# Order of the half-array matrix products in the self-attention of a Perceiver layer: batch by batch, or alternating between the two batches of a tile

## Chip, cores and metric

One core of a Trainium2 chip runs the kernel. The metric is the device time of one execution in microseconds (us). Before the change the median of 3 runs is 921.04 us (920.78 to 921.74).

## What is computed

The reference is one layer of a Perceiver with 8 batches of 64 query rows of width 256, in float32: cross-attention over 1601 context rows, self-attention, and a gated feed-forward part, each behind a layer norm and with a residual. The change touches the self-attention alone:

```
q = einsum('bsd,hpd->bhsp', x, q_w) + q_b      # 16 heads of 64
k, v likewise
scores = einsum('bhqp,bhkp->bhqk', q, k) / sqrt(64)
attn = softmax(scores, axis=2)                 # over the queries
ctx  = einsum('bhqk,bhkp->bqhp', attn, v)
out  = concat(ctx) @ l_w.T + l_b
```

## The kernel before, in words

Each engine has its own instruction list, written out by hand; semaphores order them. A token tile `i` (0 to 3) is 128 rows, that is two batches of 64 rows, called `e` = 0 and 1 in the code. A head pair `t` (0 to 7) is 128 columns.

The cross-attention fills most of the program. Behind it stand, on TensorE's list: the v, q and k projections of the first two tiles (`projection`, through `product`, L966), `self_scores(0)` and `self_scores(1)`, the projections of the other two tiles with transposes of the feed-forward weights between them (L1160), `self_heads(0)`, `self_heads(1)`, `self_scores(2)`, `self_scores(3)`, `project_self(0)` and `(1)` (L966 again), `self_heads(2)`, `self_heads(3)`, `project_self(2)`, two transposes of the next layer norm (L974), `project_self(3)`, and the feed-forward part (L966 and L1341).

`self_scores(i)` (L1263) multiplies, for each batch `e` and head pair `t`, all 128 rows of the keys `kT2` with the 128 query columns of `q2`. It has 64 output rows: batch 0 writes partitions 0 to 63 of a PSUM bank, batch 1 partitions 64 to 127 of the same bank (`SELF_BANK[i] + t // 4`). So each call uses one half of the array's columns. `self_heads(i)` (L1277) multiplies 64 rows of `v2` with 64 rows of `att` (rows 0 to 63 for batch 0, 64 to 127 for batch 1), so each call uses one half of the array's rows, and writes 128 partitions. A chunk `c` is four head pairs of one batch and fills one bank, `HEAD_BANKS[i][c]`. Chunks 0 and 1 are batch 0, chunks 2 and 3 batch 1. For tile 0 the banks are 2, 3, 0, 1. Both products are float32, and the profile shows each call as two weight loads and two matmuls, so 16 calls are 32 matmuls.

The softmax runs on VectorE and ScalarE: `soft_shift(i)` on VectorE waits for `s_filled` (one count at the end of each `self_scores`), takes column maxima (L860) and subtracts them (L864); `soft_exp(i)` is on ScalarE (L579); `soft_norm(i)` on VectorE sums (L869), inverts (L871) and multiplies (L873), and counts `att_ready`, for which `self_heads(i)` waits. The finished chunks leave PSUM in two steps: `heads2_hi` on ScalarE (L603) waits for `c_filled` and copies two halves, `heads2_lo` on VectorE (L881) waits for `c_hi` and subtracts, and counts `c_ready`. `self_scores(2)` waits for `c_ready` 4, `project_self(i)` for `c_ready` 4(i+1). `add_y` (L822) adds the result to the residual, and `transpose_xn` and `xnT_split_lo` (L662) prepare the feed-forward part.

The projections' results are moved by VectorE (v at L894, half of q at L900) and ScalarE (the other half of q at L589, k at L593, counted in `p_act`). The feed-forward weights' transposes leave through ScalarE (L541) and VectorE (L813). The wait in `self_heads(0)` at `c == 2` is for the last k tile's copy, which frees banks 0 and 1.

Of the kernel before, what the change touches and what calls it, by code (L numbers as in the profile page):

```python
# [12 lines left out]
P = 128  # L13
# [4 lines left out]
def perceiver_layer(nc, x, ctx, WQ, WK, WV, WO, bO, q_w, q_b, k_w, k_b, v_w, v_b, l_w, l_b,  # L18
# [8 lines left out]
    NB, SQ, D = x.shape  # L27
# [3 lines left out]
    NT = HD // P  # L31
# [126 lines left out]
    with ExitStack() as es:  # L158
        ps = es.enter_context(nc.psum_tensor("ps", [P, 8, 512], F32))
# [2 lines left out]
        XT = [TP, SC, SC]  # L162
        HEAD_BANKS = [(2, 3, 0, 1), (4, 5, 6, 7), (0, 1, 6, 7), (2, 3, 4, 5)]
        SELF_BANK = [4, 6, 0, 2]
        Y_BANK = [[0, 1, 2, 3], [4, 5, 6, 7], [4, 5, 6, 7]]

        def sem(name):
            return es.enter_context(nc.semaphore(name))
# [30 lines left out]
        p_filled, p_act, p_dve = sem("p_filled"), sem("p_act"), sem("p_dve")  # L199
        s_filled, col_max, s_shifted, s_exp, col_sum, col_inv, att_ready = (  # L200
            sem("s_filled"), sem("col_max"), sem("s_shifted"), sem("s_exp"), sem("col_sum"), sem("col_inv"), sem("att_ready"))
        c_filled, c_hi, c_ready = sem("c_filled"), sem("c_hi"), sem("c_ready")
# [7 lines left out]
        PROJ = [(kind, h, n) for h in range(2) for kind, count in (("v", 4), ("q", NT), ("k", NT)) for n in range(count)]  # L210
# [5 lines left out]
        def act_done(u):  # L216

            return sum(kind in "qk" for kind, _, _ in PROJ[:u + 1])
# [11 lines left out]
        def heads2_piece(i, c, half, part):  # L230

            b, t0, lo = 2 * i + c // 2, (c % 2) * 4, half * DH
            return (heads2[lo:lo + DH, part, t0:t0 + 4, b * SQ:(b + 1) * SQ],
                    ps[lo:lo + DH, HEAD_BANKS[i][c], :].rearrange("p (t n) -> p t n", n=P)[:, :, lo:lo + DH])
# [162 lines left out]
        def _(act):  # L397
# [198 lines left out]
                    wt_split_hi(wt_after(u))  # L596

            def heads2_hi(i):
                for c in range(4):
                    act.wait_ge(c_filled, 4 * i + c + 1)  # L600
                    for half in range(2):
                        dst, src = heads2_piece(i, c, half, 0)
                        ins = act.activation(dst, src, ACT.Copy)  # L603
                    ins.then_inc(c_hi, 1)

            heads2_hi(0)
            heads2_hi(1)
            soft_exp(2)
            soft_exp(3)
            table(ACT.Sqrt, 4)  # L610
            heads2_hi(2)
            ln_sqrt(2, 0)
            ln_sqrt(2, 1)
# [26 lines left out]
        def _(dve):  # L640
# [178 lines left out]
            def add_y(n, i):  # L819

                dve.wait_ge(y_filled, NI * n + i + 1)
                dve.tensor_tensor(xs[:, i, :], ps[:, Y_BANK[n][i], 0:D], xs[:, i, :], ALU.add).then_inc(x_ready, 1)  # L822

# [31 lines left out]
            def soft_shift(i):  # L855

                bank = SELF_BANK[i]
                sc = ps[:, bank:bank + 2, :].rearrange("p c (h q) -> p (c h) q", q=SQ)
# [15 lines left out]
                                  colinv[:, i % 2, :].unsqueeze(2).broadcast_to([P, 2 * NT, SQ]), ALU.mult).then_inc(att_ready, 1)  # L874

            def heads2_lo(i):
                for c in range(4):
                    dve.wait_ge(c_hi, 4 * i + c + 1)
                    for half in range(2):
                        dst, src = heads2_piece(i, c, half, 1)  # L880
                        ins = dve.tensor_tensor(dst, src, heads2_piece(i, c, half, 0)[0].bitcast(F32), ALU.subtract)  # L881
                    ins.then_inc(c_ready, 1)

            dve.wait_ge(vb_loaded, 16)
            for u, (kind, h, n) in enumerate(PROJ):
                if kind == "v":
# [5 lines left out]
                    i, c = 2 * h + n // 2, n % 2  # L892
# [14 lines left out]
                if kind == "q" and h == 1 and n == 3:  # L907
                    soft_norm(0)
            soft_norm(1)
            heads2_lo(0)  # L910
            heads2_lo(1)
            dve.wait_ge(xb_ready, 2 * NI)
            soft_shift(2)
# [3 lines left out]
            add_y(1, 0)  # L917
            add_y(1, 1)
            heads2_lo(2)
            ln_first(2, 0)  # L920
            ln_first(2, 1)
# [39 lines left out]
        def _(pe):  # L961
# [215 lines left out]
            def project(src, w, i, bank):  # L1177

                product(ps[:, bank, 0:D], NT, lambda a, t: src[a][:, t, i * P:(i + 1) * P],
                        lambda a, t: w[:, a, t, :]).then_inc(y_filled, 1)  # L1180

            def project_heads(i):
                pe.wait_ge(hp_ready, i + 1)
                pe.wait_ge(wt_ready, i + 1)
                project(headsP, WOp, i, Y_BANK[0][i])

# [67 lines left out]

            def self_scores(i):

                for e in range(2):
                    lo = e * SQ
                    for t in range(NT):
                        bank = SELF_BANK[i] + t // 4  # L1260
                        if i + e == 0 and t == NT - 1:
                            pe.wait_ge(p_act, act_done(len(PROJ) // 2 - 1))
                        ins = pe.matmul(ps[lo:lo + SQ, bank, (t % 4) * P:(t % 4 + 1) * P],  # L1263
                                        kT2[:, t, i * P + lo:i * P + lo + SQ], q2[:, t, 2 * i + e, :],
                                        start=True, stop=True)
                ins.then_inc(s_filled, 1)

            def self_heads(i):

                pe.wait_ge(att_ready, i + 1)  # L1270
                for c in range(4):
                    e, t0 = c // 2, (c % 2) * 4
                    lo = e * SQ
                    if i == 0 and c == 2:
                        pe.wait_ge(p_act, act_done(len(PROJ) - 1))
                    for t in range(t0, t0 + 4):
                        ins = pe.matmul(ps[:, HEAD_BANKS[i][c], (t - t0) * P:(t - t0 + 1) * P],  # L1277
                                        v2[lo:lo + SQ, i, t * P:(t + 1) * P],
                                        att[lo:lo + SQ, i % 2, 2 * t:2 * t + 2, :].rearrange("p h q -> p (h q)"),
                                        start=True, stop=True)  # L1280
                    ins.then_inc(c_filled, 1)

            def project_self(i):
                project([heads2[:, a, :, :] for a in range(2)], wp[3], i, Y_BANK[1][i])

# [4 lines left out]
            pe.wait_ge(p_dve, dve_done(half - 1))  # L1290
            pe.wait_ge(p_act, act_done(half - 2))
            self_scores(0)
            self_scores(1)
            for u in range(half, len(PROJ)):
                projection(u)
            pe.wait_ge(p_dve, dve_done(len(PROJ) - 1))
            pe.wait_ge(p_act, act_done(len(PROJ) - 3))
            self_heads(0)
            pe.wait_ge(wt_ready, WT_N)
            self_heads(1)  # L1300
            pe.wait_ge(c_ready, 4)
            self_scores(2)
            self_scores(3)
            pe.wait_ge(c_ready, 8)
            project_self(0)
            project_self(1)
            pe.wait_ge(s_shifted, 3)
            self_heads(2)
            pe.wait_ge(s_shifted, 4)
            pe.wait_ge(x_ready, NI + 2)  # L1310
# [22 lines left out]
            def down(u):  # L1333
# [5 lines left out]
                for i in range(2 * h, 2 * h + 2):  # L1339
                    for a, c in ((0, 0), (0, 1), (1, 0)):  # L1340
                        ins = pe.matmul(ps[:, Y_BANK[2][i], 0:D], hTp[:, a, m, i * P:(i + 1) * P], fp[2][:, c, m, :],  # L1341
                                        start=(m == 0 and a + c == 0), stop=(m == NM - 1 and a == 1))
# [41 lines left out]
```

## Time and profile before

| | us |
|---|---|
| median of 3 runs | 921.04 |
| profiled execution: span from first to last instruction | 918.6 |
| difference between the two | 2.4 |
| first `self_scores` pair to the end of the span | 824.84 to 918.6 |

The rows below come from one profiled execution. Times are from the span's start. PE is TensorE's matmul, PEld its weight load, DVE is VectorE, ACT is ScalarE. "PEclk" is the granted TensorE clock as a share of 2.4 GHz; a share of 0.5 is 1.2 GHz. "x64" is a count of instructions; in a view by stretches "(x12)" counts every instruction that is in flight at some moment of the stretch. A bracket such as [0.68 <-PE ps L1263] says that the engine stood idle for 0.68 us before this instruction, and what ended the wait.

### The profile page before, as it was taken

Reading aid. Unit: us, or ns where it says so; the run is one execution under the profiler, and the core shown is the slowest. Engines: PE = TensorE matmul, PEld = TensorE weight load, DVE = VectorE, ACT = ScalarE, POOL = GpSimd, SP = SyncE. Lnnn points to the kernel's source line nnn. Section 1 sums busy time; section 2 is a strip of 40 time slices with the busy share of each in tenths; the row PEclk is TensorE's granted clock in tenths of the full one; section 3 lists DMA queues with packets and bytes.
Section 4 is the critical chain, followed back from the end, with each engine's and each line's share of the span. In section 5 each row is a group of like instructions: output and inputs, shape, how many; then the busy total and the mean of one; then the engine's idle time right before and its main releaser. Section 6 shows DMA issues by size and latency. Waiting matters only on the chain.

```text
span 918.6 us, 16003 instructions
## 1 busy us (share of the span) xinstructions
PE 899.7 (98%) x5978; PEld 842.7 (92%) x5978; DVE 526.5 (57%) x1068; ACT 441.3 (48%) x999; POOL 126.3 (14%) x51
## 2 busy tenths in 40 slices
PE   6999999999999999999999999999999999999988
PEld 5899999999999999999999999999999998888988
DVE  7655555555555555565556555655555555778885
ACT  5544544444444544454445444544454444555552
POOL 6600030002100130004000400040000002380000
PEclk9999999999999999999999999999999999999999
DMA  7100020002000100010002000100004001130000
GB/s 243 74 1 1 1 72 1 1 1 73 0 0 0 71 0 0 0 71 0 0 0 71 0 0 0 39 32 0 0 0 138 1 1 47 58 116 1 2 1 24
DMA packets 14193, 26.17 MB, mean 28 GB/s; under 512 B 2760, under 2 KB 12240, under 8 KB 13136
## 3 DMA queue, kind: packets, MB, share of 16 engines
q1 hardware_dynamic: 11504, 25.18, 7.9%
q10 hardware_dynamic: 2656, 0.53, 0.3%
q8 instruction: 23, 0.38, 0.2%
q14 instruction: 10, 0.08, 0.0%
HBM read 25.18 MB, written 0.52 MB: 28 GB/s over the span
## 4 chain that ended last, share of the span: by engine, by line
PE 93%; DVE 5%; ACT 1%; issue 1%; DMA 0%; DVEq 0%
PE ps L1046 31%; PE ps L1139 21%; PE ps L1141 11%; PE ps L1031 10%; PE ps L966 7%; PE ps L1037 3%; PE ps L1061 3%; PE ps L1021 2%; PE ps L1054 2%; PE ps L1263 1%; PE ps L1341 1%; DVE heads L881 1%; PE ps L1277 1%; DVE xn L657 1%; DVE fp L813 1%
## 5 line engine op out<-in xcount | busy, mean ns | idle before, releaser
L1046 PE MATMUL ps<-ctxT,qp 128*128 128x400 f32 (+1 forms) x1536 | 334.0, 358 | 0.2
L1139 PE MATMUL ps<-ctxs,probsT 128*128 (+2 forms) x832 | 309.5, 409 | 0.0
L1046 PEld LDWEIGHTS ps<-ctxT,qp 128*128 128x128 f32 x1536 | 264.2, 189 | 4.8 <-DVE ctxT L699 1.9
L1141 PE MATMUL ps<-ctxs,probsT 128*128 (+2 forms) x832 | 231.9, 279 | 0.0
L706 DVE TENSOR_TENSOR probsT<-ps,probsT 128x512 fp32r<-128x512 f32 (+1 forms) x256 | 150.2, 588 | 126.6 <-ACT probsT L456 125.5
L1139 PEld LDWEIGHTS ps<-ctxs,probsT 128*128 128x128 f32 (+1 forms) x832 | 156.6, 188 | 29.3
L456 ACT ACTIVATE probsT<-ps 128x512 fp32r<-128x512 f32 (+1 forms) x256 | 132.0, 516 | 86.9 <-PE ps L1031 86.1
L1141 PEld LDWEIGHTS ps<-ctxs,probsT 128*128 128x128 f32 (+1 forms) x832 | 157.3, 189 | 0.0
L1031 PE MATMUL ps<-ident,probs 128*128 128x128 f32 (+1 forms) x832 | 132.8, 273 | 2.2 <-issue 1.2
L1031 PEld LDWEIGHTS ps<-ident,probs 128*128 128x128 f32 (+1 forms) x832 | 102.1, 140 | 11.9 <-issue 1.8
L466 ACT ACTIVATE probs<-ps,negmax 128x1200 f32<-128x1200 f32 x64 | 80.8, 1262 | 61.1 <-DVE negmax L727 61.1
L351 POOL CAST ctxs<-raw 128x3072 f32 (+3 forms) x16 | 25.2, 1575 | 516.7 <-PE ps L1141 501.4
L720 DVE TENSOR_REDUCE rowmax<-ps 128x1 f32<-128x1200 f32 x64 | 89.5, 1398 | 2.2 <-PE ps L1046 2.2
L732 DVE TENSOR_TENSOR rowsum<-expsum 128x1 f32<-128x1 f32 x64 | 15.7, 246 | 112.7 <-ACT probs L468 112.6
L740 DVE SCALAR_TENSOR_TENSOR o_sb<-ps,rinv,o_lo 128x256 f32<-128x256 f32 x64 | 31.0, 484 | 78.9 <-ACT o_lo L475 78.9
L475 ACT ACTIVATE o_lo<-ps,rinv 128x256 f32<-128x256 f32 x64 | 30.4, 475 | 80.3 <-PE ps L1141 79.5
L356 POOL TENSOR_TENSOR ctxs<-raw,ctxs 128x3072 f32 (+3 forms) x16 | 60.3, 3772 | 2.5 <-POOL ctxs L351 1.1
L480 ACT ACTIVATE oT<-ps 128x256 f32<-128x256 f32 x64 | 24.7, 386 | 64.5 <-PE ps L1054 64.5
L699 DVE TENSOR_TENSOR ctxT<-ps,ctxT 128x512 fp32r<-128x512 f32 (+1 forms) x64 | 35.7, 572 | 26.5 <-ACT ctxT L450 26.2
L484 ACT ACTIVATE headsT<-ps 64x64 f32 (+1 forms) x64 | 13.9, 217 | 73.4 <-PE ps L1061 73.4
L450 ACT ACTIVATE ctxT<-ps 128x512 fp32r<-128x512 f32 (+1 forms) x64 | 32.1, 506 | 31.1 <-PE ps L1021 30.3
L1061 PE MATMUL ps<-oT,WVs 128*128 128x128 f32 x256 | 38.9, 274 | 0.4 <-ACT oT L480 0.4
(101 smaller groups left out, 936.4 us busy)
## 6 DMA issues: line engine op xcount, KB each, us to landing
raw<-in_ctx_dram SPq DMA_DIRECT2D x8, 1536.0 KB
WKs<-in_L_xattn_WK_dram SPq DMA_DIRECT2D x4, 256.0 KB, 5.1
WQs<-in_L_xattn_WQ_dram SPq DMA_DIRECT2D x4, 256.0 KB, 6.1
WVs<-in_L_xattn_WV_dram SPq DMA_DIRECT2D x1, 1024.0 KB, 11.9
nat<-in_L_attn_q_w_dram SPq DMA_DIRECT2D x1, 1024.0 KB, 5.4
nat<-in_L_attn_k_w_dram SPq DMA_DIRECT2D x1, 1024.0 KB, 8.0
nat<-in_L_attn_v_w_dram SPq DMA_DIRECT2D x1, 1024.0 KB, 10.3
WOs<-in_L_xattn_WO_dram SPq DMA_DIRECT2D x1, 1024.0 KB, 5.1
```

The lines of the kernel that those rows point to most:

```text
L356: pool.tensor_tensor(ctxs[0:rows, b % 2, j0:j1, 1, :], raw[0:rows, j0:j1, :], ctxs[0:rows, b % 2, j0:j1, 0, :].bitcast(F32), ALU.subtract) ...
L456: act.activation(probsT[0:rows, 0, j0:j1, :].rearrange("p j n -> p (j n)"), ps[0:rows, ring_bank(i), 0:(j1 - j0) * P], ACT.Copy).then_inc( ...
L466: act.activation(probs[:, par, 0:CL].rearrange("p (c n) -> p c n", c=NC - 1), ps[:, SC:SC + NC - 1, 0:CW], ACT.Exp, bias=negmax[:, par:par ...
L699: dve.tensor_tensor(ctxT[:, 1, :, j0 * P:j0 * P + w], src, ctxT[:, 0, :, j0 * P:j0 * P + w].bitcast(F32), ALU.subtract).then_inc(ring_free ...
L706: dve.tensor_tensor(probsT[0:rows, 1, j0:j1, :].rearrange("p j n -> p (j n)"), ps[0:rows, ring_bank(i), 0:(j1 - j0) * P], probsT[0:rows, 0 ...
L720: dve.tensor_reduce(rowmax[:, par, 0:1], ps[:, SC:SC + NC - 1, 0:CW], AX.XY, ALU.max)
L966: ins = pe.matmul(out, left(a, k), right(c, k), start=(k == 0 and a + c == 0), stop=(k == n - 1 and a == 1))
L1031: ins = pe.transpose(ps[0:r, ring_bank(i), c:c + P], probs[:, t % 2, j * P:j * P + r], ident[:])
L1046: ins = pe.matmul(ps[:, SC + n, 0:w], qp[:, a, k, :], ctxT[:, c, k, n * CW:n * CW + w], start=(r == 0), stop=(r == len(order) - 1))
L1061: ins = pe.matmul(ps[:, MISC, 0:P], WVs[:, k, t * P:(t + 1) * P], oT[:, k, :], start=(k == 0), stop=(k == KD - 1))
L1139: pe.matmul(ps[:, ACC, :], probsT[0:r, 0, j, :], ctxs[0:r, b % 2, j, :, :].rearrange("p a d -> p (a d)"), start=(j == 0), stop=False)
L1141: ins = pe.matmul(ps[:, ACC, 0:D], probsT[0:r, 1, j, :], ctxs[0:r, b % 2, j, 0, :], start=False, stop=(j == NJ - 1))
```

## The change

In `self_scores` the loop over batches moves inside the loop over head pairs, so that a call of batch 0 is followed by one of batch 1. In `self_heads` the loop over chunks gives way to head pairs outside and batches inside; the chunks are now completed in the order 0, 2, 1, 3, and ScalarE and VectorE take them in this order (`HEAD_ORDER`). The wait for the last k copy stands ahead of all of `self_heads(0)`. The wait for the first half's last k copy in `self_scores(0)` stays at head pair 7.

```diff
+        HEAD_ORDER = (0, 2, 1, 3)
...
             def heads2_hi(i):
-                for c in range(4):
-                    act.wait_ge(c_filled, 4 * i + c + 1)
+                for n, c in enumerate(HEAD_ORDER):
+                    act.wait_ge(c_filled, 4 * i + n + 1)
...
             def heads2_lo(i):
-                for c in range(4):
-                    dve.wait_ge(c_hi, 4 * i + c + 1)
+                for n, c in enumerate(HEAD_ORDER):
+                    dve.wait_ge(c_hi, 4 * i + n + 1)
...
             def self_scores(i):
-                for e in range(2):
-                    lo = e * SQ
-                    for t in range(NT):
-                        bank = SELF_BANK[i] + t // 4
-                        if i + e == 0 and t == NT - 1:
-                            pe.wait_ge(p_act, act_done(len(PROJ) // 2 - 1))
+                for t in range(NT):
+                    bank = SELF_BANK[i] + t // 4
+                    if i == 0 and t == NT - 1:
+                        pe.wait_ge(p_act, act_done(len(PROJ) // 2 - 1))
+                    for e in range(2):
+                        lo = e * SQ
                         ins = pe.matmul(ps[lo:lo + SQ, bank, (t % 4) * P:(t % 4 + 1) * P],
...
             def self_heads(i):
                 pe.wait_ge(att_ready, i + 1)
-                for c in range(4):
-                    e, t0 = c // 2, (c % 2) * 4
-                    lo = e * SQ
-                    if i == 0 and c == 2:
-                        pe.wait_ge(p_act, act_done(len(PROJ) - 1))
-                    for t in range(t0, t0 + 4):
-                        ins = pe.matmul(ps[:, HEAD_BANKS[i][c], (t - t0) * P:(t - t0 + 1) * P],
+                if i == 0:
+                    pe.wait_ge(p_act, act_done(len(PROJ) - 1))
+                for t in range(NT):
+                    for e in range(2):
+                        lo = e * SQ
+                        ins = pe.matmul(ps[:, HEAD_BANKS[i][2 * e + t // 4], (t % 4) * P:(t % 4 + 1) * P],
                                         v2[lo:lo + SQ, i, t * P:(t + 1) * P],
                                         att[lo:lo + SQ, i % 2, 2 * t:2 * t + 2, :].rearrange("p h q -> p (h q)"),
                                         start=True, stop=True)
-                    ins.then_inc(c_filled, 1)
+                        if t % 4 == 3:
+                            ins.then_inc(c_filled, 1)
```

## Rows read from the trace of the kernel before

**Rows 1.** The chain that ended last, from 824 us on: start, duration, what.

```profile
824.89 5.99 PE ps L1263 x64
...
837.30 0.47 ACT q L589
...
849.79 3.84 PE ps L966 x30
853.63 6.32 PE ps L1277 x64
859.95 6.00 PE ps L1263 x64
865.98 1.24 DVE colmax L860
...
884.16 7.52 PE ps L966 x48
```

**Rows 2.** Timeline of PE, the half-array blocks: start, duration, what.

```profile
824.84 6.05 PE L1263 MATMUL ps<-q,kT 128*64 128x128 f32 x64
853.56 6.39 PE L1277 MATMUL ps<-att,v 64*128 64x128 f32 x64
```

**Rows 3.** Stretches of L1263: length, PE busy (x), PEld busy (x), granted clock, DMA.

```profile
825.00:825.10 0.10, 0.10 (x3) 0.10 (x3) 1.00 0.00 0
825.00:826.08 1.08, 1.08 (x12) 1.08 (x12) 1.00 0.00 0
826.00:826.28 0.28, 0.28 (x6) 0.28 (x5) 1.00 0.00 0
826.00:826.52 0.52, 0.52 (x11) 0.52 (x9) 1.00 0.00 0
```

**Rows 4.** The same for L1277, PE and PEld.

```profile
853.80:853.89 0.09, 0.09 (x3) 0.09 (x3) 1.00 0.00 0
853.80:854.89 1.09, 1.09 (x12) 1.09 (x11) 1.00 0.05 15
855.00:855.10 0.10, 0.10 (x4) 0.10 (x3) 1.00 0.00 0
855.00:855.34 0.34, 0.34 (x9) 0.34 (x8) 1.00 0.00 0
```

**Rows 5.** Timeline of DVE behind the first score block.

```profile
828.19 1.22 DVE L860 TENSOR_REDUCE colmax<-ps 128x16 f32<-128x1024 f32 x1 [3.41 <-PE ps L1263]
...
832.18 1.22 DVE L864 TENSOR_TENSOR att<-ps,colmax 128x1024 f32<-128x1024 f32 x1
833.32 1.28 DVE L894 TENSOR_TENSOR v<-ps,vb_row 128x512 f32<-128x512 f32 x2
835.23 0.69 DVE L894 TENSOR_TENSOR v<-ps,vb_row 128x512 f32<-128x512 f32 x1 [0.63 <-PE ps L966]
836.59 0.69 DVE L894 TENSOR_TENSOR v<-ps,vb_row 128x512 f32<-128x512 f32 x1 [0.67 <-PE ps L966]
```

**Rows 6.** Timeline of ACT around the first block of value products.

```profile
853.66 0.47 ACT L593 ACTIVATE kT<-ps,kb_col 128x256 f32<-128x256 f32 x1 [0.24 <-PE ps L966]
854.75 6.42 ACT L603 ACTIVATE heads<-ps 64x256 fp32r<-64x256 f32 x16 [0.61 <-PE ps L1277]
```

**Rows 7.** Timeline of DVE from the first chunk to the second softmax.

```profile
855.55 7.08 DVE L881 TENSOR_TENSOR heads<-ps,heads 64x256 fp32r<-64x256 f32 x16 [1.83 <-ACT heads L603]
863.31 1.23 DVE L860 TENSOR_REDUCE colmax<-ps 128x16 f32<-128x1024 f32 x1 [0.68 <-PE ps L1263]
...
865.98 1.23 DVE L860 TENSOR_REDUCE colmax<-ps 128x16 f32<-128x1024 f32 x1 [0.18 <-PE ps L1263]
```

**Rows 8.** Stretches: length, busy time of PE, PEld, DVE, ACT, POOL, granted clock, DMA.

```profile
863.30:884.15 20.85, 18.41 (x168) 17.74 (x166) 19.85 (x39) 10.67 (x23) 0.00 (x0) 1.00 0.01 2
...
884.00:886.00 2.00, 1.84 (x14) 1.85 (x15) 1.87 (x6) 0.00 (x0) 0.00 (x0) 0.93 0.00 0
886.00:888.00 2.00, 2.00 (x11) 2.00 (x10) 0.02 (x1) 0.20 (x1) 0.00 (x0) 0.50 0.00 0
888.00:890.00 2.00, 2.00 (x14) 2.00 (x14) 1.40 (x6) 0.20 (x1) 0.00 (x0) 0.72 0.00 0
```

**Rows 9.** Timeline of PE: the wait ahead of the last self-attention projection.

```profile
884.16 4.26 PE L966 MATMUL ps<-wp,heads 128*128 128x256 f32 x24 [2.45 <-DVE heads L881]
```

## The prediction, made before the result was known

> **What bounds the kernel now.** I read the chain of waits first, from the first touched instruction on. It holds four stretches. From 824.84 to 837.30 us it runs on TensorE: the first score block, then v projections. From 837.30 to 849.79 it goes back and forth between ScalarE and VectorE (the q tiles and the feed-forward weights). From 849.79 to 865.98 TensorE again: projections, the first block of value products, the second score block. From 865.98 to 884.16 VectorE: softmax and evacuation; behind that TensorE up to the end [rows 1]. So of the four half-array blocks three stand on the chain (the first two, 5.99 and 6.32 us, and the second score block, 6.00), and the second block of value products is beside VectorE's work. In 863.30 to 884.15 VectorE is busy for 19.85 of 20.85 us [rows 8]: whatever TensorE saves there turns into idle time.
>
> Next the pace inside the blocks, by stretches of one line. A count takes in every instruction in flight, so of two stretches that begin together the difference is what starts between their ends. In the middle of a batch of scores 12 - 3 = 9 matmuls start in 0.98 us, 0.109 us each. Where batch 0 hands over to batch 1 it is 11 - 6 = 5 in 0.24 us [rows 3]. For the value products it is 9 in 1.00 us (0.111 each), and at the seam 5 in 0.24 us [rows 4]. The reader is to see that calls on different halves of the array already run side by side, on column halves as on row halves, weight loads included, wherever both halves have work within reach; now that is only at the seams. That is why 64 matmuls take 6.05 us and not 64 x 0.109 = 6.98 [rows 2, 3].
>
> **The change, part by part.** I count in the times of the trace before.
>
> *Scores, first block.* Nothing is added or removed; 64 matmuls change order. The paced cost per half stays 0.109 us. Two streams of 32 take 31 x 0.109 = 3.38 us; the first weights and half a step add about 0.1, and the last matmul's own length 0.27 (an estimate: at 0.109 us apart some 2.5 were in flight, the 3 of [rows 3]). That gives 3.75 us against 6.05: **2.3 us less**. The trace doesn't show two halves writing the same bank for a whole block; at the seams they write different banks. Bounds: 0.05 us per matmul (the seam's 0.24 / 5) and 0.109 (no pairing at all, the seams lost too, 7.2 us, 1.1 more than now). I take half of 0.109, since the seam's row is the nearest.
> Does the 2.3 reach the next stretch? The 16 pairs of tile 0 are full after 15 x 0.109 + 0.37 = 2.0 us, so the first maximum starts at 826.9 instead of 828.19. Four operations, about 1.24 us apart, end by 831.9 (now 832.18 + 1.22 = 833.40). The first two v additions follow up to 833.1. The third waits for TensorE today, by 0.63 us, and the fourth by 0.67; 2.3 earlier they would start at 832.9 and 834.3 [rows 5]. So VectorE delays the third by 0.2 us and still waits for the fourth: q starts the full 2.3 us earlier, and the ScalarE-VectorE stretch behind it moves as a whole.
>
> *The moved wait.* `self_heads(0)` now waits ahead of its first call for the last k copy, which ends at 853.66 + 0.47 = 854.13; the block starts at 853.56 today [rows 2, 6]. That is **0.6 us** of new TensorE idle time. Behind it on TensorE stand the value products, and for them ScalarE and VectorE wait. Today the same wait stands at chunk 2, after 16 matmuls, where it is long over.
>
> *Value products, first block.* Two streams give 31 x 0.111 + 0.4 = 3.85 us instead of 6.39. The first chunk is complete after 8 matmuls of its own half, as today, so ScalarE's first copy moves from 854.75 by the 0.6 to 855.35, and chunk 2 is ready right behind it. The 16 copies and 16 subtractions then run without a gap: VectorE's 7.08 us end at 862.63 + 0.6 = 863.25 [rows 6, 7]. Today VectorE waits after them, 0.68 us, for the scores until 863.31. With the change TensorE is done with the block at 854.2 + 3.85 = 858.0, waits for the fourth chunk's evacuation (856.15 + half of 7.08 = 859.7) and has the scores of tile 2 at 861.7. So the 0.6 is paid out of VectorE's 0.68, and that is nearly all that this block changes: **0.05 us less**. TensorE's 2.5 us become idle time.
>
> *Scores, second block.* Tile 3 is complete by 863.6, so the wait of 0.18 us before its maximum [rows 7] goes: **0.2 us less**. What is late next is VectorE, up to 884.16 [rows 1, 9].
>
> *Value products, second block.* ScalarE and VectorE take its chunks after `soft_norm` and `add_y`, which VectorE sets. Nothing. The cover is VectorE's 19.85 busy us [rows 8]; without it the block would give at most 2.5 us more.
>
> *The new chunk order on ScalarE and VectorE* is free: the same operations in the same number, and both lists change together.
>
> Sum: -2.3 - 0.05 - 0.2 = -2.55, taken as 2.5 us. The profiled span of 918.6 becomes 916.1. The runs' median stands 2.4 us above that span, and nothing here touches what lies outside it: 921.04 - 2.5 = **918.5 us**.
>
> **The rivals.** *A. The clock.* After the 2.45 us wait at 884.16 [rows 9] the granted clock falls to 0.50 (1.2 GHz) for a while. By the clock shares 0.93, 0.50 and 0.72 of three stretches of 2 us the loss is up to 0.14 + 1.00 + 0.56 = 1.7 us [rows 8], and TensorE is the bound there. That wait remains, and the change puts further idle time ahead of it: some 1.7 us before `self_scores(2)` (858.0 to 859.7), about 1.5 us before each of `self_heads(2)` and `(3)`, and again before `project_self(2)`. A fall between 858 and 881 costs little, since TensorE has slack there. A second loss of this size behind 884.16 would bring 918.5 + 1.7 = 920.2, no change that could be told. If the fall comes earlier, and the clock is back by 884.16, the time is 916.8. For a second loss: less work in the 10 us ahead. Against: the stretch 863.30 to 884.15 holds 18.41 busy us of 20.85 at a clock of 1.00.
> *B. No pairing (the slower one).* Place: the score blocks. The two halves of a pair write one bank, which the seams don't show. If each call then waits for the last, the first block takes 7.2 us (+1.1), and the scores of tile 3 come at 859.7 + 7.2 + 0.05 = 867.0 instead of 865.98 (+1.0): 921.04 + 2.1 = 923.1. If the value products don't pair either, `self_heads` ends at 861.5 and the second block of scores begins 1.8 us later still: 924.9. It decides from about 0.09 us per matmul on (6.05 less the 0.37 of start and end, over 63), where the block takes as long as today. The Trainium skill (TensorE: Matmul & The Clock Gate, Part 3, "What overlaps and what doesn't") speaks for this: a weight load overlaps running matmuls only where the row groups differ, and column halves share theirs. By it the sum would be 923.1 and not 918.5. The seam in the scores says otherwise: 9 - 5 = 4 weight loads start in its 0.24 us against 9 in 0.98 [rows 3], so I give it little.
> *C. VectorE keeps part of it.* If the v additions and not TensorE start the ScalarE-VectorE stretch, the first block gives what VectorE's own end gains, 833.40 - 831.9 = 1.5 us, and the time is 921.04 - 1.5 = 919.5. Against: VectorE waits for TensorE before both last additions [rows 5].
>
> **How the numbers follow.** What a measurement here can tell from no change is about 0.2%, 1.8 us: faster means below 919.2, slower above 922.9. Forecast 0.62; A with the loss gone (916.8) 0.09; A with a second loss (920.2) 0.13; C 0.07; B for the scores 0.05, for both 0.04. Faster: 0.62 + 0.09 = 0.71. Same: 0.13 + 0.07 = 0.20. Slower: 0.09. The range takes in both cases of A, with 0.2 us for spread on either side, 916.6 to 920.4, and C; it leaves out B.
>
> **What the profile after would show.** L1263 and L1277 in blocks of about 3.8 us, with matmuls 0.055 us apart; the first q of the second half at about 835.0 instead of 837.30; a TensorE wait of 0.6 us for ScalarE's L593 ahead of L1277; `self_scores(2)` waiting for VectorE's L881; no VectorE wait for L1263 at the second softmax; project_self(3) some 2.5 us earlier, with the clock falling once behind it. Blocks of 6 us or more would make the prediction wrong at its first step; a second stretch at 0.50 behind the last wait, at its last.

## The result and the profile after

The changed kernel took 917.78 us (median of 6 runs, 916.69 to 919.09), the kernel before 921.12 us (6 runs). The ratio is 0.9964, with a 95% interval from 0.9953 to 0.9976. Measured a second time (`changed_again`, below) it was 918.55 us against 920.89 us of the kernel before, ratio 0.9973 (0.9964 to 0.9983). The span of the profiled execution fell from 918.6 to 916.0 us. In the new kernel file a line has come in at L165, so L1263 is L1264 there, L881 is L882 and so on; the matmul of `self_heads` is L1277 in both.

First the timeline of PE of the changed kernel. Its first and second row answer to [rows 2], the last to [rows 9]; the waits in brackets are new but for the last.

```profile
824.67 3.71 PE L1264 MATMUL ps<-q,kT 128*64 128x128 f32 x64
...
851.80 3.84 PE L1277 MATMUL ps<-att,v 64*128 64x128 f32 x64 [0.66 <-ACT kT L594]
857.35 3.71 PE L1264 MATMUL ps<-q,kT 128*64 128x128 f32 x64 [1.70 <-DVE heads L882]
860.99 6.02 PE L967 MATMUL ps<-wp,heads 128*128 128x256 f32 x48
868.57 2.06 PE L1277 MATMUL ps<-att,v 64*128 64x128 f32 x32 [1.56 <-DVE att L874]
871.87 2.06 PE L1277 MATMUL ps<-att,v 64*128 64x128 f32 x32 [1.24 <-DVE xs L823]
875.25 3.14 PE L967 MATMUL ps<-wp,heads 128*128 128x256 f32 x24 [1.33 <-DVE heads L882]
...
881.45 4.57 PE L967 MATMUL ps<-wp,heads 128*128 128x256 f32 x24 [2.63 <-DVE heads L882]
```

All four blocks are shorter by 2.3 to 2.6 us (3.71 instead of 6.05 and 6.06 for the scores, 3.84 instead of 6.39 for the first value products; the second value products, 6.39 before too, now come in two parts of 2.06). But behind the first block every one of them now begins with a wait for ScalarE or VectorE. From the start of the first score block to the start of the last self-attention projection it took 884.16 - 824.84 = 59.32 us; now it takes 881.45 - 824.67 = 56.78, that is 2.54 less. This reading repeats: two further traces with the changed kernel's blocks (`changed_again`, `filler`) give 56.78 again, and `before_filler` gives 59.32 as the kernel before did.

The pace within the blocks, by stretches of L1264 and then of L1277, as in [rows 3, 4]:

```profile
825.00:825.10 0.10, 0.10 (x7) 0.10 (x4) 1.00 0.00 0
825.00:826.08 1.08, 1.08 (x25) 1.08 (x22) 1.00 0.00 0
...
853.80:853.89 0.09, 0.09 (x7) 0.09 (x5) 1.00 0.00 0
853.80:854.89 1.09, 1.09 (x24) 1.09 (x22) 1.00 0.00 0
```

In the same 0.98 us in which 9 score matmuls started, 25 - 7 = 18 do now, 0.054 us apart; of the value products 24 - 7 = 17 in 1.00 us, against 9. Of weight loads for the scores it is 22 - 4 = 18. The pairing that stood only at the seams now runs through whole blocks, also with both column halves on one bank.

VectorE, behind the first score block and behind the first chunks; the rows answer to [rows 5, 7]:

```profile
826.68 1.23 DVE L861 TENSOR_REDUCE colmax<-ps 128x16 f32<-128x1024 f32 x1 [4.85 <-PE ps L1264]
...
831.47 1.96 DVE L895 TENSOR_TENSOR v<-ps,vb_row 128x512 f32<-128x512 f32 x3
834.09 0.69 DVE L895 TENSOR_TENSOR v<-ps,vb_row 128x512 f32<-128x512 f32 x1 [0.67 <-PE ps L967]
834.82 0.49 DVE L901 TENSOR_SCALAR q<-ps,qb_col 64x256 f32<-64x256 f32 x1
...
853.77 7.08 DVE L882 TENSOR_TENSOR heads<-ps,heads 64x256 fp32r<-64x256 f32 x16 [2.53 <-ACT heads L604]
860.88 1.22 DVE L861 TENSOR_REDUCE colmax<-ps 128x16 f32<-128x1024 f32 x1
862.13 1.22 DVE L865 TENSOR_TENSOR att<-ps,colmax 128x1024 f32<-128x1024 f32 x1
863.28 1.22 DVE L861 TENSOR_REDUCE colmax<-ps 128x16 f32<-128x1024 f32 x1
```

Three v additions now run without a gap and the fourth still waits for TensorE, so q starts at 834.82. The 16 subtractions take the same 7.08 us, and neither maximum behind them waits for scores any more: the 0.68 and 0.18 us of [rows 7] are gone.

The clock, in stretches with columns as in [rows 8]:

```profile
861.00:881.44 20.44, 13.69 (x142) 12.93 (x140) 19.63 (x39) 10.67 (x23) 0.00 (x0) 1.00 0.00 1
...
881.30:884.80 3.50, 3.35 (x16) 3.35 (x17) 1.88 (x6) 0.20 (x1) 0.00 (x0) 0.51 0.00 0
884.80:886.80 2.00, 2.00 (x19) 2.00 (x18) 0.71 (x2) 0.00 (x0) 0.00 (x0) 1.00 0.00 0
```

TensorE is busy for 13.69 of 20.44 us ahead of the last projection, VectorE for 19.63. The clock stays at 1.00 there and falls to 1.2 GHz at the end of the wait of 2.63 us, once, as in the kernel before. Such a fall of 3.5 us at half the clock takes 0.002 off the mean clock of a whole execution: of the ten profiles of this study the nine with a mean of 0.998 show one fall each, and the one with 1.000 shows none. Of the six timed executions of the changed kernel three have a mean clock of 1.000 (916.69, 917.09, 917.33 us) and three 0.998 (918.22, 918.51, 919.09): the fall comes in some executions and not in others.

### The profile page after: what moved, and what is told of

It is laid out like the page before. It is cut to its first block, busy times and chain, and to the rows that moved or that the text cites. A ratio compares the mean times of both kernels' runs of the same rounds, so it can differ in the third digit from the quotient of the medians.

```text
span 916.0 us, 16004 instructions
## 1 busy us (share of the span) xinstructions
PE 889.8 (97%) x5978; PEld 832.3 (91%) x5978; DVE 522.4 (57%) x1068; ACT 441.4 (48%) x999; POOL 126.6 (14%) x51
## 4 chain that ended last, share of the span: by engine, by line
PE 91%; DVE 6%; ACT 2%; issue 1%; DMA 0%; ACTq 0%; DVEq 0%
PE ps L1047 31%; PE ps L1140 21%; PE ps L1142 11%; PE ps L1032 10%; PE ps L967 6%; PE ps L1038 3%; PE ps L1062 3%; PE ps L1022 2%; PE ps L1055 2%; DVE heads L882 1%; PE ps L1342 1%; DVE xn L658 1%; DVE fp L814 1%; DMA xs<-in_x_dram 0%; PE ps L1161 0%
```

## The experiments

Each result is the median of its runs, beside runs of the kernel before on the same chip: 920.60 us (28 runs) for the first four, 920.89 (21 runs) for the others. "In the trace" means from the start of the first score block to the start of the last self-attention projection, 59.32 us before and 56.78 after. It leaves out both the program's beginning and the stretch in which the clock falls in the profiles above.

**The first score block alone** (`first_scores`): the kernel before, with the changed loop, here called `self_scores_alt`, for tiles 0 and 1

```diff
-            self_scores(0)
-            self_scores(1)
+            self_scores_alt(0)
+            self_scores_alt(1)
```

> Only the first score block (tiles 0 and 1) alternates; scores of tiles 2 and 3 and all value products are as before. My theory: this block carries nearly all of the gain, since what follows it starts 2.3 us earlier and VectorE's stretch swallows the rest. Expected: block of 3.7 us instead of 6.05, first q of the second half at about 835.0, 918.8 us (2.3 less than before). Rival (the gain comes from all four blocks, about equal parts): 920.3, 0.8 less.

Measured: 918.62 us, ratio 0.9981 (0.9972 to 0.9990). PE's timeline:

```profile
825.76 3.71 PE L1276 MATMUL ps<-q,kT 128*64 128x128 f32 x64
...
882.76 4.46 PE L966 MATMUL ps<-wp,heads 128*128 128x256 f32 x24 [2.45 <-DVE heads L881]
```

In the trace 57.00 us, 2.32 less than before. One block of four carries nine tenths of the gain. The runs agree when they are compared at the same mean clock: at 0.998 they average 918.72 us (8 runs) against 920.97 (16), 2.25 less. The medians lie only 1.98 apart, because 12 of the 28 runs beside it have no fall and only 2 of its 11.

**All the rest without the first score block** (`all_but_first`): the changed kernel, with the loop of before, here called `self_scores_old`, for tiles 0 and 1

```diff
-            self_scores(0)
-            self_scores(1)
+            self_scores_old(0)
+            self_scores_old(1)
```

> The complement: the first score block is as before, everything else of the change is in. My theory: TensorE saves 7 us in three blocks and nearly all of it becomes idle time; the 0.6 us of the moved wait are paid from VectorE's wait of 0.68. Expected: 0.25 us less than before, 920.9. Rival (equal parts): 918.7. Rival (the moved wait is on the path): 921.2 to 921.7.

Measured: 920.97 us, ratio 1.0012 (1.0003 to 1.0021).

```profile
825.04 6.05 PE L1264 MATMUL ps<-q,kT 128*64 128x128 f32 x64
854.49 3.84 PE L1290 MATMUL ps<-att,v 64*128 64x128 f32 x64 [0.66 <-ACT kT L594]
860.03 3.71 PE L1277 MATMUL ps<-q,kT 128*64 128x128 f32 x64 [1.70 <-DVE heads L882]
...
884.13 4.63 PE L967 MATMUL ps<-wp,heads 128*128 128x256 f32 x24 [2.63 <-DVE heads L882]
```

In the trace 59.09 us, 0.23 less than before, as expected; 2.32 and 0.23 add up to the 2.54 of the whole change within 0.01. Yet the runs are not faster: by its median, 0.37 us above the kernel before, the rival with the moved wait on the path (0.2 to 0.7 more) would be right. The trace speaks against that rival up to the last projection. From that projection's start to the end of the span it takes 34.66 us against 34.48, so 0.18 of the 0.23 are lost again where the clock falls (4.63 us for the projection's 24 matmuls, 4.26 before). Whether the change causes this or the fall happened to come earlier in this one execution is not shown. At a mean clock of 0.998 the runs average 921.02 us (6) against 920.97 (16), so a gain of 0.23 can't be seen in them.

Three of its 11 runs have a mean clock of 0.996 (921.98, 922.91, 923.79 us), by the mean two falls; of the 28 runs of the kernel before beside it none has. That the new waits bring a second fall does not follow: the changed kernel, which has the same waits, has 0.996 in one of 18 runs, and the kernel before has it in four of the 21 runs of the later group. No run at 0.996 was profiled, so where a second fall stands is open.

**Work in the last wait** (`filler`, `before_filler`): the same edit in the changed kernel and in the kernel before; `project_self(3)` overwrites what the extra matmuls write (the loop stands in a helper function there, and is written out here)

```diff
             transpose_xn(2, 1)
+            for n in range(20):
+                pe.matmul(ps[:, 7, 0:D], heads2[:, 0, n % NT, 2 * P:3 * P], wp[3][:, 0, n % NT, :],
+                          start=True, stop=True)
             pe.wait_ge(c_ready, 16)
```

> The changed kernel with 20 extra matmuls of 0.12 us each, whose result is overwritten, in TensorE's wait ahead of the last self-attention projection (2.6 us). My theory on the spread of the changed kernel's runs (916.7 to 919.1; clock 1.000 in the three lowest, 0.998 in the three highest): the fall of the clock there comes from this wait, in some executions. Expected: clock 1.000 in every run, 917.0 us, spread under 1 us. Rival (the fall comes from the four waits ahead of it, or from elsewhere): 917.8 with clocks of 0.998 as often as without the filler.

> The kernel before with the same 20 extra matmuls in the same wait (2.45 us). My theory: the clock falls there in the kernel before too; without the fall it takes 919.5 us at a clock of 1.000, 1.6 less. Rival (the fall isn't due to this wait): 921.1, unchanged.

Measured: 917.18 us for the changed kernel (ratio to the kernel before 0.9967, 0.9955 to 0.9979), with four of 6 runs at 1.000; 919.41 for the kernel before (0.9992, 0.9983 to 1.0001, so no difference that can be told), with nine of 11 at 1.000. Neither had it in every run. Both profiles were taken in a run with a fall, and show where it went; first `filler`, then `before_filler`:

```profile
45.70:49.20 3.50, 3.50 (x15) 3.38 (x14) 0.76 (x2) 0.80 (x2) 0.00 (x0) 0.51 0.02 7
881.00:889.00 8.00, 7.77 (x65) 7.57 (x64) 6.25 (x19) 2.97 (x9) 0.00 (x0) 1.00 0.00 0
```

```profile
797.80:801.30 3.50, 3.50 (x19) 3.50 (x19) 2.60 (x7) 1.18 (x3) 0.20 (x1) 0.51 0.60 162
882.00:886.00 4.00, 3.94 (x33) 3.73 (x33) 3.82 (x10) 2.64 (x7) 0.00 (x0) 1.00 0.00 0
```

Behind the filled wait the clock stays at 1.00; the fall then stands at 45.70 us, shortly after the program's beginning, or at 797.80, in the projections behind the weight transposes. Both follow another wait of TensorE, of 1.83 us; again `filler` and then `before_filler` ("issue" means that the profile shows nothing that was waited for):

```profile
45.35 0.75 PE L1032 MATMUL ps<-ident,probs 128*128 128x128 f32 x4 [1.83 <-issue]
```

```profile
796.43 0.66 PE L1160 MATMUL ps<-ident,nat 128*128 128x128 f32 x4 [1.83 <-DVE wp L813]
```

The second of these waits stands with 1.83 us in all ten traces, and only in this one a fall follows it. In the seven profiles without the filler the fall stands at the last self-attention projection; in the three with it none does. Over all kernels of this study 19 of 27 runs with the filler have a clock of 1.000, and 30 of 96 without it; for the kernel before on one chip it is nine of 11 against 12 of 28. So the wait is one cause of the fall, and not the only one. The expectation of 1.000 in every run fell.

**The changed kernel again** (`changed_again`), no edit

> The changed kernel unaltered, beside the kernel before on one chip. My theory: work gives 2.5 us (first block 2.3, the rest 0.25) and the clock the remainder by chance. Sorted by the granted clock of each run, both groups (1.000 and 0.998) are 2.5 us below the same group of the kernel before, and each fall costs 1.3 to 1.6 us. Rival (the change itself does away with the fall): nearly all runs at 1.000, 3.3 us or more below the kernel before.

Measured: 918.55 us, ratio 0.9973 (0.9964 to 0.9983). Sorted by clock (mean us, runs in brackets):

| clock | before | changed | difference |
|---|---|---|---|
| 1.000 | 919.69 (7) | 917.02 (1) | -2.67 |
| 0.998 | 921.17 (10) | 918.64 (10) | -2.53 |
| 0.996 | 922.72 (4) | 919.74 (1) | -2.98 |

Only the middle row has more than one changed run. The first measurement agrees with it: its three runs at 1.000 average 917.04 us, its three at 0.998 918.61. Within a group the change gives what its work gives. A fall costs 1.5 us on the way from 1.000 to 0.998 before (1.3 among the 28 runs beside the first experiments), and 1.6 after; in the traces the 24 matmuls of the last projection take 4.57 us across a fall and 3.13 without (`banks_filler`, below). The rival falls: the change does not do away with the fall. It had simply struck three of six runs in the first measurement, and 11 of 12 here.

**The first chunks on the banks that come free first** (`free_banks`), in the changed kernel

```diff
-        HEAD_BANKS = [(2, 3, 0, 1), ...
+        HEAD_BANKS = [(2, 0, 3, 1), ...
...
-                if i == 0:
-                    pe.wait_ge(p_act, act_done(len(PROJ) - 1))
                 for t in range(NT):
+                    if i == 0 and t == 4:
+                        pe.wait_ge(p_act, act_done(len(PROJ) - 1))
```

> The changed kernel with the banks of the first value products ordered 2, 0, 3, 1 by chunk, so that the first four pairs write the two banks that come free first, and the wait for the last k copy moved from ahead of the block to its second half. My theory: VectorE no longer waits for scores behind these chunks in the changed kernel, so the 0.66 us of TensorE's wait are now on the path. Expected: no TensorE wait ahead of L1277, VectorE's subtractions end 0.6 us earlier, 0.6 us less than the changed kernel (3.1 less than before). Rival (the wait is covered, as the kernel before had 0.68 us of slack there): no difference from the changed kernel.

Measured: 916.92 us, ratio 0.9958 (0.9943 to 0.9973).

```profile
825.47 3.71 PE L1264 MATMUL ps<-q,kT 128*64 128x128 f32 x64
851.87 3.84 PE L1277 MATMUL ps<-att,v 64*128 64x128 f32 x64
857.44 3.71 PE L1264 MATMUL ps<-q,kT 128*64 128x128 f32 x64 [1.73 <-DVE heads L882]
...
881.55 4.41 PE L967 MATMUL ps<-wp,heads 128*128 128x256 f32 x24 [2.63 <-DVE heads L882]
```

The wait for ScalarE's L594 is gone, and the trace gives 56.08 us, 0.70 less than the changed kernel. In the runs it is 0.6 less at a clock of 1.000 (916.38 in three runs against 917.02 in one) and 0.8 less at 0.998 (917.84 in three against 918.64 in ten). The wait that was paid for by VectorE's slack in the forecast had used that slack up; without it the gain of the value products passes on.

**Both together** (`banks_filler`): the two edits above

> The bank order of free_banks and the 20 filler matmuls ahead of the last self-attention projection together. My theory: 0.6 from the banks, and most runs without a fall of the clock behind that wait: 916.4 or 4.2 us below the kernel before, mean clock 1.000 in three runs of four or more. Rival (the filler only moves the fall to another place that costs as much): same median as free_banks.

Measured: 916.67 us, ratio 0.9962 (0.9950 to 0.9974); six of 10 runs at 1.000 (three of four had been expected), three at 0.998, one at 0.996. Its profile has no fall at the last projection:

```profile
880.99 3.13 PE L967 MATMUL ps<-wp,heads 128*128 128x256 f32 x24 [0.24 <-DVE heads L882]
```

It can't be told from `free_banks`, so this run alone does not exclude its rival, that the filler only moves the fall. Both are faster than the kernel before, and by the trace (56.08 us each) faster than the changed kernel.

**A coarser alternation** (`grain`): `GRAIN` is the number of head pairs of one batch in a run, by tile

```diff
+            GRAIN = (2, 2, 4, 4)
...
-                for t in range(NT):
-                    for e in range(2):
+                w = GRAIN[i]
+                for t, e in [(t0 + d, e) for t0 in range(0, NT, w) for e in range(2) for d in range(w)]:
```

> The changed kernel with a coarser alternation: two head pairs of a batch at a time (4 matmuls) in tiles 0 and 1, four at a time (8 matmuls) in tiles 2 and 3. At the seams of the kernel before the other half began when 3 matmuls of the first were left. My theory (a reach of 3 matmuls ahead): runs of 4 pair nearly as well, a block of 64 scores in 3.9 to 4.4 us; runs of 8 pair only in 3 of 8, 64 scores in about 5 us, 64 value products in about 5. Rival (any order with both halves at hand pairs fully): 3.7 us at either grain. Rival (only call by call pairs): 6 us at either.

Measured: 918.34 us, in a single run.

```profile
824.66 3.75 PE L1266 MATMUL ps<-q,kT 128*64 128x128 f32 x64
851.84 3.91 PE L1279 MATMUL ps<-att,v 64*128 64x128 f32 x64 [0.66 <-ACT kT L594]
857.38 4.54 PE L1266 MATMUL ps<-q,kT 128*64 128x128 f32 x64 [1.63 <-DVE heads L882]
...
868.61 2.79 PE L1279 MATMUL ps<-att,v 64*128 64x128 f32 x32 [0.74 <-DVE att L874]
871.90 2.79 PE L1279 MATMUL ps<-att,v 64*128 64x128 f32 x32 [0.51 <-DVE xs L823]
...
881.49 4.63 PE L967 MATMUL ps<-wp,heads 128*128 128x256 f32 x24 [2.64 <-DVE heads L882]
```

Runs of 4 matmuls pair almost as well as single calls (3.75 and 3.91 us against 3.71 and 3.84), better than the 3.9 to 4.4 expected for the scores. Runs of 8 pair in part: 4.54 for the scores, less than the 5 expected, and 2 x 2.79 = 5.58 for the value products, more than expected. Both rivals fall. The reach of 3 itself can be read off the second score block:

```profile
857.40:857.86 0.46, 0.46 (x4) 0.46 (x5) 1.00 0.00 0
857.40:857.88 0.48, 0.48 (x6) 0.48 (x7) 1.00 0.00 0
```

Four matmuls of the first run of 8 start by themselves; then two start in 0.02 us, by the spacing of those behind them the fifth and the first of the other half, with three of the run still to come. Why the value products lose more than the scores was not followed up. And 2.3 us more in the blocks on tiles 2 and 3 (0.83 in the scores, 1.46 in the value products) change next to nothing in the total: 881.49 - 824.66 = 56.83 us against 56.78. The waits of 1.56 and 1.24 us become 0.74 and 0.51.

## Why the prediction was right, and where it missed

- *Pairing.* Predicted at half of 0.109 us, 3.75 us for 64 scores and 3.85 for 64 value products; measured 0.054, 3.71 and 3.84. Rival B falls. The rule that was weighed against it, of the Trainium skill (TensorE: Matmul & The Clock Gate, Part 3), does not hold for column halves here: 18 weight loads for the scores start in 0.98 us while matmuls of the other half run, and the block takes 3.71 us, not the 7.2 of rival B.
- *The first block's 2.3 us reach the end.* Shown by `first_scores`: 2.32 us in the trace. Rival C falls: the fourth v addition still waits for TensorE by 0.67 us. One reading of the chain was off, without weight in the sum: from 838.37 to 849.79 us it runs on VectorE alone, not back and forth with ScalarE; the stretch moves as a whole either way.
- *The moved wait.* Predicted 0.6, measured 0.66 us; covered against the kernel before, since `all_but_first` gains 0.23 with it in the trace. Not free against the changed kernel without it: 0.70 us, by `free_banks`. The forecast had said that the slack of 0.68 pays for it; it did not say that this slack was then a gain forgone.
- *The other three blocks.* Predicted 0.25 us less in all; `all_but_first` shows 0.23 in the trace, and `grain` that the block lengths on tiles 2 and 3 hardly matter (2.3 us more there cost 0.05). The runs of `all_but_first` are too few to show a gain of this size.
- *The sum.* Predicted 2.55 us, 2.54 in the trace, 2.53 in the largest group of equal clock.
- *The step that missed is the clock.* The prediction took the fall behind the last wait for a fixed part of the kernel before, and only its number in the changed kernel for open. In fact 19 of the 49 runs of the kernel before that stand beside the experiments have none, 26 have one and 4 have two by their mean clock. The first measurement of the changed kernel held three runs with and three without, so its median is 0.7 us under the forecast of 918.5; in `changed_again`, with one of 12 without, it is 918.55. How near the first median came was thus a matter of the draw, and of the 3.34 us between the first two medians only about 2.5 are the work that the change saves. The case of rival A in which the loss is gone (916.8, at 0.09) was met by half of the first six runs, but not as the prediction had it: by their mean clock of 1.000 the fall does not come earlier in them, it does not come at all. Rival A had the price right in kind, at up to 1.7 us for a loss measured at 1.3 to 1.6. A second fall behind the last wait is seen in no profile; mean clocks of 0.996 stand in one of 18 runs of the changed kernel, three of 11 of `all_but_first` and four of 49 of the kernel before.

## What to carry to other kernels

In this kernel matmuls that use only half of the array run side by side if a call for the other half stands within reach, with at most three matmuls of the running half still ahead of it; the seam between two batches in an old trace shows this before anything is changed. What the shorter blocks are worth is decided by who ends last behind each: here one block of four gave nine tenths of the gain, and the others turned into waits. Where a reordering pulls a wait forward, see whether another order of the buffers does away with the wait: here that gave another 0.7 us.

## What was not expected of the hardware

- Alternating every 4 matmuls is nearly as good as every 2 (3.75 against 3.71 us); at every 8 a part is lost (4.54), since the other half begins only when three matmuls of the run are left.
- The clock falls to 1.2 GHz in some executions of one and the same kernel and not in others (19 of 49 runs of the kernel before have no fall). Where a profile shows the fall, TensorE was near the end of a wait or had left one at most 1.6 us before: waits of 2.45 to 2.64 us at the last projection, of 1.83 us ahead of 45.70 and of 797.80 in the kernels with the filler. The wait ahead of 797.80 stands with the same 1.83 us in nine other traces and no fall follows it there, so the wait alone does not decide, and what does is open. Each fall costs about 1.5 us (1.3 to 1.6), more than half of what this change gives. Runs should be sorted by their mean clock before differences of this size are read.
